# Mixture-of-experts stage: row tiles of 128 in place of 256

## The edit

ST goes from 256 to 128. The number of tiles NST goes from 39 to 71, the rows that they hold from 9984 to 9088. Each tile has one gather and one scatter in place of two, one second product of 24 matmuls in place of two, and a first product of 48 matmuls of 128 columns in place of 256. A PSUM bank now holds four blocks of hidden columns, so a tile has NQ = 2 handovers of four blocks in place of 4 of two; the banks, GELU's buffer and the output bank are doubled over two tiles, which come to as many as before. VectorE splits the first half of tile j+1, copies the transposed rows of j+2, and then splits the second half.

```diff
-ST = 256
+ST = 128
-NSC = NSP * ST // P
+NSC = NSP
+        MQ = 512 // ST
+        NQ = MC // MQ
 # TensorE
 def rows_t(j, par, jh):
-                            for s_ in range(2):
-                                last = T.transpose(dst[:, w, c, s_ * P:(s_ + 1) * P], xgat[:, par, s_, w * D + c * P:w * D + (c + 1) * P], idf)
+                            last = T.transpose(dst[:, w, c, :], xgat[:, par, w * D + c * P:w * D + (c + 1) * P], idf)
 def hidden(j, par, e):
-                    for q in range(4):
-                        pe.wait_ge(sem("gelu_done"), 4 * j + q + 1)
-                        for m in (2 * q, 2 * q + 1):
+                    for q in range(NQ):
+                        pe.wait_ge(sem("gelu_done"), NQ * j + q + 1)
+                        for v in range(MQ):
+                            m = MQ * q + v
...
-                                    last = T.matmul(ps[:, H1 + q, (m % 2) * ST:(m % 2 + 1) * ST], lw, xsT[:, par, w, c, :],
+                                    last = T.matmul(ps[:, H1 + NQ * par + q, v * ST:(v + 1) * ST], lw, xsT[:, par, w, c, :],
 def project(j, par, e):
-                    for s_ in range(2):
-                        pe.wait_ge(sem("ey_done"), 2 * j + s_ + 1)
...
+                    pe.wait_ge(sem("ey_done"), j + 1)
+                    for m in range(MC):
+                        if m % MQ == 0:
+                            pe.wait_ge(sem("hlo_ready"), NQ * j + m // MQ + 1 + 2 * NQ)
...
+                                last = T.matmul(ps[:, YB2[par], 0:D], hid[:, par, w, m * ST:(m + 1) * ST], rw,
 # ScalarE
-                    for q in range(4):
-                        act.wait_ge(sem("eh_ps"), 4 * j + q + 1)
-                        for v in range(2):
-                            last = A.activation(gel[:, q, v * ST:(v + 1) * ST], ps[:, 1 + q, v * ST:(v + 1) * ST], ACT.Gelu,
+                    for q in range(NQ):
+                        act.wait_ge(sem("eh_ps"), NQ * j + q + 1)
+                        for v in range(MQ):
+                            last = A.activation(gel[:, NQ * par + q, v * ST:(v + 1) * ST], ps[:, 1 + NQ * par + q, v * ST:(v + 1) * ST], ACT.Gelu,
 # VectorE
-                        split(j + 1, 1 - u)
+                        split(j + 1, 1 - u, 0)
                         rows_t(j + 2, u)
-                        V_.tensor_copy(gather_now[:, u], cols(gidx, j + 4)).then_inc(sem("gidx_ready"), 1)
+                        next_index(j + 4, u)
+                        split(j + 1, 1 - u, 1)
                         output(j, u, expert_of(j))
                         take_gates(j + 2, u, expert_of(j + 2))
 # GpSimd
 def scatter(j, par):
-                    for s_ in range(2):
-                        n = 2 * j + s_
-                        hold(pool, "ey_out", n + 1)
-                        hold(pool, "scattered", 16 * n)
...
+                    hold(pool, "ey_out", j + 1)
+                    hold(pool, "scattered", 16 * j)
```

More of the change, by code:

```diff
@@ L224, in build @@
         xsT = ra.take([2, 2, KC, ST], F16)
+        ra.take([2 * KC * ST])
         rxn = area[:, xsT0:xsT0 + GT * D].rearrange("p (t d) -> p t d", t=GT)
@@ L247, in build @@
         exf, exi = ra.take([NSP]), ra.take([NSP]).bitcast(I32)
[L249 to L255, removed]
+        gather_now, scatter_now = ra.take([2]).bitcast(I32), ra.take([2]).bitcast(I32)
+        gcur = ra.take([2])
+        xgat = area[:, 4 * M:4 * M + 2 * (ROWW // 2)].bitcast(F16).rearrange("p (a n) -> p a n", a=2)
+        xgf = area[:, 4 * M:4 * M + 2 * (ROWW // 2)].rearrange("p (a n) -> p a n", a=2)
+        yb = area[:, 0:2 * D].rearrange("p (a n) -> p a n", a=2)
         xall = X[:].rearrange("p t d -> p (t d)")
-        hid = xall[:, 0:4096].bitcast(F16).rearrange("p (a w n) -> p a w n", a=2, w=2)
+        hid = xall[:, 0:2048].bitcast(F16).rearrange("p (a w n) -> p a w n", a=2, w=2)
         gel = xall[:, 4096:6144].rearrange("p (q n) -> p q n", q=4)
@@ L343, in _ @@
             sp.dma_start(b2t, eb2.partition_broadcast(P)).then_inc(sem("b2_in"), 16)
-            sp.wait_ge(sem("scattered"), 16 * 2 * NST)
+            sp.wait_ge(sem("scattered"), 16 * NST)
         KV_DMAS, PREP_DMAS = 4, 4
@@ L698, in rows_t @@
                 def rows_t(j, par, jh):
-                    pe.wait_ge(sem(("gathered_even", "gathered_odd")[par]), 32 * (jh + 1))
+                    pe.wait_ge(sem(("gathered_even", "gathered_odd")[par]), 16 * (jh + 1))
                     pe.wait_ge(sem("xsT_ready"), j + 1)
-                    dst = ps[:, XTB, :].bitcast(F16).rearrange("p (w c n) -> p w c n", w=2, c=KC)
+                    dst = ps[:, XTB, 0:ST * KC].bitcast(F16).rearrange("p (w c n) -> p w c n", w=2, c=KC)
                     for w in range(2):
                         for c in range(KC):
-                            for s_ in range(2):
-                                last = T.transpose(dst[:, w, c, s_ * P:(s_ + 1) * P], xgat[:, par, s_, w * D + c * P:w * D + (c + 1) * P], idf)
+                            last = T.transpose(dst[:, w, c, :], xgat[:, par, w * D + c * P:w * D + (c + 1) * P], idf)
                     last.then_inc(sem("xsT_ps"), 1)
@@ L723, in project @@
                 def project(j, par, e):
-                    for s_ in range(2):
-                        pe.wait_ge(sem("ey_done"), 2 * j + s_ + 1)
[L726 to L735, removed]
+                    pe.wait_ge(sem("ey_done"), j + 1)
+                    n = 0
+                    for m in range(MC):
+                        if m % MQ == 0:
+                            pe.wait_ge(sem("hlo_ready"), NQ * j + m // MQ + 1 + 2 * NQ)
+                        for a, w in ((0, 0), (0, 1), (1, 0)):
+                            rw = WE[:, bass.ds(e, 1), 4 * M + a * 2 * M + m * D:4 * M + a * 2 * M + (m + 1) * D].rearrange("p a n -> p (a n)")
+                            last = T.matmul(ps[:, YB2[par], 0:D], hid[:, par, w, m * ST:(m + 1) * ST], rw,
+                                            start=n == 0, stop=n == 3 * MC - 1)
+                            n += 1
+                    last.then_inc(sem("ey_ps"), 1)
                 rows_t(0, 0, 0)
@@ L935, in experts, with gelu @@
                 act.wait_ge(sem("ex_ready"), 1)
-                def gelu(j):
+                def gelu(j, par):
                     e = act.value_load(exi[0:1, j:j + 1] if isinstance(j, int) else exi[0:1, bass.ds(j, 1)], min_val=0, max_val=E - 1)
-                    for q in range(4):
-                        act.wait_ge(sem("eh_ps"), 4 * j + q + 1)
-                        act.wait_ge(sem("hlo_ready"), 4 * j + q + 1)
-                        for v in range(2):
-                            last = A.activation(gel[:, q, v * ST:(v + 1) * ST], ps[:, 1 + q, v * ST:(v + 1) * ST], ACT.Gelu,
-                                                bias=b1t[:, bass.ds(e * MC + 2 * q + v, 1)], scale=1.0 / WS)
+                    for q in range(NQ):
+                        act.wait_ge(sem("eh_ps"), NQ * j + q + 1)
+                        act.wait_ge(sem("hlo_ready"), NQ * j + q + 1)
+                        for v in range(MQ):
+                            last = A.activation(gel[:, NQ * par + q, v * ST:(v + 1) * ST], ps[:, 1 + NQ * par + q, v * ST:(v + 1) * ST], ACT.Gelu,
+                                                bias=b1t[:, bass.ds(e * MC + MQ * q + v, 1)], scale=1.0 / WS)
                         last.then_inc(sem("gelu_done"), 1)
-                gelu(0)
+                gelu(0, 0)
                 with act.Fori(0, (NST - 1) // 2) as r:
@@ L949, in experts @@
                     for u in range(2):
-                        gelu(2 * r + u + 1)
-            act.sem_inc(sem("gelu_done"), 4)
+                        gelu(2 * r + u + 1, 1 - u)
+            act.sem_inc(sem("gelu_done"), 2 * NQ)
             act.sem_inc(sem("p_ready"), 2)
@@ L1417, in cols @@
                 def cols(ap, j):
-                    return ap[:, bass.ds(2 * j, 2)]
+                    return ap[:, bass.ds(j, 1)]
                 def rows_t(j, par):
                     dve.wait_ge(sem("xsT_ps"), j + 1)
-                    after(dve, "eh_ps", 4 * j - 4)
-                    V_.tensor_copy(xsT[:, par], ps[:, 0, :].bitcast(F16).rearrange("p (w c n) -> p w c n", w=2, c=KC)).then_inc(sem("xsT_ready"), 1)
+                    after(dve, "eh_ps", NQ * j - NQ)
+                    V_.tensor_copy(xsT[:, par], ps[:, 0, 0:ST * KC].bitcast(F16).rearrange("p (w c n) -> p w c n", w=2, c=KC)).then_inc(sem("xsT_ready"), 1)
@@ L1425, in take_gates @@
                 def take_gates(j, par, e):
-                    after(dve, "ey_out", 2 * j - 2)
-                    V_.tensor_copy(gcur[:, par].unsqueeze(2), xgf[:, par, :, bass.ds(e + D, 1)]).then_inc(sem("gate_ready"), 1)
+                    after(dve, "ey_out", j - 1)
+                    V_.tensor_copy(gcur[:, par:par + 1], xgf[:, par, bass.ds(e + D, 1)]).then_inc(sem("gate_ready"), 1)
                 def expert_of(j):
```

(48 more changed lines are left out.)

## What the kernel has to compute

```
logits = einsum('bsh,eh->bse', x, Wr); probs = softmax(logits)
top_v, top_i = top_k(probs, 2); top_v = top_v / sum(top_v)
out = zeros_like(x)
for e in range(8):
    w_e = sum(where(top_i == e, top_v, 0.0))
    h = gelu(einsum('bsh,mh->bsm', x, W1[e]) + b1[e])      # 256 -> 1024
    y = einsum('bsm,hm->bsh', h, W2[e]) + b2[e]            # 1024 -> 256
    out = out + y * w_e
x = x + tanh(g_ffn[1]) * out
```

## Baseline

| | |
|---|---|
| median of 3 runs | 1331.06 us (1328.75 to 1333.96) |
| span of the profiled execution | 1330.2 us |
| PE (TensorE matmul) busy | 1048.7 us, 79% |
| DVE (VectorE) busy | 957.1 us, 72% |
| POOL (GpSimd) busy | 657.8 us, 49% |
| ACT (ScalarE) busy | 580.4 us, 44% |
| first product, L718 | 1872 matmuls, 216.1 us busy |
| second product, L732 | 1872 matmuls, 210.6 us busy |
| chain that ended last | PE 55%, DVE 26%; L718 16%, L732 15% of the span |

### Its profile

One profiled execution on the slowest core, in us unless ns is written; L12 is line 12 of the kernel. 1 busy time (PEld: TensorE's weight loads), 2 busy tenths in 40 slices (PEclk: granted clock), 3 DMA queues, 4 the chain that ended last, 5 costly groups with the idle time before them and its releaser, 6 DMA issues.

```text
span 1330.2 us, 29717 instructions
## 1 busy us (share of the span) xinstructions
PE 1048.7 (79%) x9299; PEld 730.5 (55%) x9300; DVE 957.1 (72%) x2053; ACT 580.4 (44%) x995; POOL 657.8 (49%) x504
## 2 busy tenths in 40 slices
PE   7778999855655666899998532159999999999996
PEld 3334554433333442444554332148888888888886
DVE  4787887848888868678885588946666666666664
ACT  2434545527876973455545256013333323232321
POOL 4345565634644544466554456334444444445444
PEclk9678999877766886899998855569999999999999
DMA  7000000012111100000000076022222222222231
GB/s 249 1 0 1 2 0 0 1 49 101 38 43 47 48 1 1 1 1 2 1 0 1 33 237 236 4 65 37 43 42 48 46 43 48 48 48 45 44 47 16
DMA packets 49038, 57.19 MB, mean 43 GB/s; under 512 B 10626, under 2 KB 43780, under 8 KB 48852
## 3 DMA queue, kind: packets, MB, share of 16 engines
q0 software_dynamic: 15168, 19.50, 8.9%
q1 hardware_dynamic: 28436, 28.55, 6.7%
q10 hardware_dynamic: 5376, 8.39, 1.8%
HBM read 39.50 MB, written 18.74 MB: 44 GB/s over the span
## 4 chain that ended last, share of the span: by engine, by line
PE 55%; DVE 26%; issue 7%; ACT 6%; POOL 3%; DMA 1%; DVEq 1%; SPq 0%; POOLq 0%; ACTq 0%
PE ps L718 16%; PE ps L732 15%; DVE WE L1053 4%; DVE area L1100 4%; PE ps L489 3%; PE ps L435 2%; PE ps L503 2%; PE ps L486 2%; PE ps L487 2%; PE ps L488 2%; PE ps L469 2%; PE ps L706 1%; ACT WE L855 1%; PE ps L391 1%; DVE WE L1036 1%
## 5 line engine op out<-in xcount | busy, mean ns | idle before, releaser
L943 ACT ACTIVATE X<-ps,b1t 128x256 f32<-128x256 f32 x312 | 130.7, 470 | 341.7 <-PE ps L718 341.7
L1670 POOL DMA_INDIRECT out<-area x78 | 130.6, 1674 | 203.8 <-DMA out<-area 114.4
L718 PE MATMUL ps<-area,WE 128*128 128x256 f16 x1872 | 216.1, 276 | 5.7 <-DVE area L1423 3.4
L732 PE MATMUL ps<-WE,X 128*128 x1872 | 210.6, 273 | 0.0
L1570 POOL TENSOR_TENSOR area<-WE,area 128x512 f16<-128x512 f32 (+1 forms) x112 | 139.6, 1252 | 138.5 <-ACT WE L798 138.1
L718 PEld LDWEIGHTS ps<-area,WE 128*128 x1872 | 183.3, 99 | 35.3 <-issue 11.1
L732 PEld LDWEIGHTS ps<-WE,X 128*128 128x128 f16 x1872 | 181.6, 98 | 20.3
L795 ACT ACTIVATE area<-ps 128x512 f16<-128x512 f32 (+1 forms) x160 | 95.9, 599 | 156.3 <-PE ps L489 156.3
L1053 DVE TENSOR_REDUCE WE<-ps 128x8 bf16<-128x616 f32 x128 | 101.1, 795 | 48.7 <-PE ps L435 48.1
L1442 DVE TENSOR_TENSOR X<-X 128x512 f16<-128x512 f32 x156 | 108.0, 692 | 5.4
L503 PE MATMUL ps<-WE,area 128*128 128x51 f16 (+3 forms) x1920 | 80.8, 189 | 29.3 <-DVE area L1100 24.4
(11 more groups left out here) (217 smaller groups left out, 1992.9 us busy)
## 6 DMA issues: line engine op xcount, KB each, us to landing
area<-ew SPq DMA_DIRECT2D x16, 512.0 KB, 3.7
area<-ew ACTq DMA_DIRECT2D x16, 512.0 KB, 5.5
rows<-area SPq DMA_DIRECT2D x8, 512.0 KB, 3.0
out<-X SPq DMA_DIRECT2D x8, 512.0 KB, 6.1
X<-x SPq DMA_DIRECT2D x3, 1024.0 KB, 11.2
area<-fw SPq DMA_DIRECT2D x2, 1024.0 KB, 11.3
area<-rows,area POOLq DMA_INDIRECT x82, 2.8
out<-area POOLq DMA_INDIRECT x78, 3.8
```

The source lines that it names most:

```text
L718: last = T.matmul(ps[:, H1 + q, (m % 2) * ST:(m % 2 + 1) * ST], lw, xsT[:, par, w, c, :], start=n == 0, stop=n == 5)
L732: last = T.matmul(ps[:, YB2[s_], 0:D], hid[:, par, w, m * ST + s_ * P:m * ST + (s_ + 1) * P], rw, start=n == 0, stop=n == 3 * MC - 1)
L943: last = A.activation(gel[:, q, v * ST:(v + 1) * ST], ps[:, 1 + q, v * ST:(v + 1) * ST], ACT.Gelu, bias=b1t[:, bass.ds(e * MC + 2 * q + v, ...
L1670: G.indirect_dma_start(out, bass.IndirectOffsetOnAxis(ap=scatter_now[:, par, s_:s_ + 1], axis=0), yb[:, par, s_, :], None, bounds_check=B ...
```

## Timing with the edit

Change in run time: +11.6%.

| | before | after |
|---|---|---|
| median | 1330.8 us (4 runs) | 1485.26 us (4 runs, 1478.29 to 1487.98) |
| ratio | | 1.1156, 95% interval 1.1122 to 1.119 |
| profiled span | 1330.2 us | 1485.6 us |
| first matmul of the stage's first product | 880.2 us | 877.8 us |
| last matmul begins | 1319.5 us | 1476.5 us |

What follows compares the result with a forecast made beforehand. TensorE was taken to bound the experts' stage: 402 us of tiles plus 14 us idle make about 416 us for 433, 17 us less. With 5 us less at the end, the kernel takes 1309 us, range 1290 to 1330.

Steps and rivals of the forecast that it cites:

- The step of a matmul of 128 columns: Experts' first product on TensorE: a matmul of 128 columns steps every 58 ns, where 256 columns take about 110 ns.
- The idle time between tiles: TensorE's issue idle time in the experts' stage, 7.3 us over 19 loop rounds, doubles to 14 us with 35.
- The work of the array: Experts' stage on TensorE: 52 x 58 ns + 24 x 110 ns = 5.7 us a tile, 402 us for 71.
- The end: After TensorE stops, 10 us before the program does: one scatter to a tile instead of two saves 5 us.
- The thin margin: Experts' stage: VectorE at somewhat over 4 us and scatters every 4.7 us should fit in a tile's 5.8 us.
- the strongest way to the other side: Per-tile weight loads, register work, handshakes don't shrink or scatters exceed 5.8 us: 6.3 us tiles, kernel 1340 us; slower, chance 0.11.

## Review

### Why the prediction was wrong

Predicted were 1309 us, in a range of 1290 to 1330 us; the kernel took 1485.26 us, 1.1156 times the time before.

**The main cause.** TensorE's sequencer, the part that runs register instructions and hands matmuls on to the array, bounds the new tile, and not the array itself. The weights' address depends on an expert's number that is known only at run time, so each new address costs a register instruction on TensorE's own sequencer: 48 per tile, for 256 rows and for 128 alike, one every 124 ns or, with other register work between, 130 ns on average, or 6.2 us, and two reads of the number from SBUF, 1.5 us. With 256 rows these 8 us were hidden behind 11.1 us of matmuls. With 128 rows the array needs 5.5 us, the tile takes 8.5 us, and there are 71 of them. With fixed addresses in both products and no reads, and nothing else changed, the kernel with 128 rows took 1279.54 us, 206 us less; the same edit in the kernel with 256 rows gave 1323.77 us, 7 us less than its 1330.33 us.

**The step of a matmul of 128 columns: this was the term that failed.** I took it from transposes of 128 columns (56 ns) and added 2 ns for "matmuls that also take the expert from a register". The transposes have fixed addresses. Measured were (4.35 - 0.227) / 47 = 88 ns, 1.5 us per tile more, or about half of the 2.8 us by which a tile of 8.5 us missed the forecast's 5.7 us. The array does reach 56 ns: with fixed addresses 48 matmuls took 2.85 us. They also took 2.85 us when the address came from a register but was computed once per product; so the price is the instruction that computes an address, not the operand. The Trainium skill, TensorE: Matmul & The Clock Gate, "Wait — 56ns, not 53.3ns?", gives 55.6 ns from start to start for 128 columns at full clock; the 56 ns of the run with fixed addresses agree.

**The idle time between tiles was undersized.** I read 7.3 us of idle time put down to issue as a cost of the loop's rounds and doubled it to 14 us. In the same row of the kernel after (the weight loads of the first product) it was 92.3 us, and before the matmuls themselves 73.7 us, 0.94 to 1.4 us at nearly every tile. It is the time of the two reads of the expert's number, and in each second tile of the loop's branch, which the array sees once the sequencer is no longer ahead: taking the number from the loop's round counter by register arithmetic, without a read, removed the gap and gave 1384.55 us, about 101 us less, with all waits between the engines left in. A small idle time before was not a small piece of work; it was what was left uncovered of a large one: 2.1 us of branch and reads in each round, behind 17 matmuls of 109 ns that had been handed on. In the kernel after only 5 or 6 matmuls are left to begin at that place.

**The work of the array was right.** I forecast 5.7 us per tile and 402 us for 71; with the sequencer free a tile took 5.52 us, 392 us in all, for 10.9 us and 426 us of the same edit with 256 rows. Fewer padded rows are worth the 34 us between these, if nothing else limits. Those two kernels differ by 44 us; 8 us of the rest is that the first product began earlier (870.5 for 878.5 us), which no run here explains.

**The end.** I gave 5 us for one scatter less. From the start of the last matmul to the end of the program were 10.7 us before and 9.1 us after, so 1.6 us of difference.

**The thin margin was not where I put it.** I feared the scatters, each of which waits for the one before at 4.7 us. They came 8.7 us apart in the changed kernel, and even at 5.52 us a tile they held up no matmul. That weight loads, register work or handshakes of a tile don't shrink with it stood in the prediction as the strongest way to the other side, at 6.3 us a tile and 1340 us. The register work was the one of the three that bound, but no price had been read for it, and the tile took 8.5 us: the sequencer's instructions are left out of the busy times and show only in the view of one line, where 46 ns each can be read, and 130 ns from one start to the next.

**What stays open.** What fills the rest of the 124 ns beside the 46 ns that an address instruction is shown to run isn't known, nor what stops the sequencer at 17 matmuls ahead: both are readings of the traces, and no run varied them. With the address instructions of the first product alone taken away a tile took 6.02 us, not the 5.52 us of the array. The 17 matmuls account for that in size: with the transposes and the second product behind them they are 3.8 us of the array's work, and the sequencer's work until the next tile is 4.0 us, or 4.5 us where a round of the loop ends.

### What to carry to other kernels

Count TensorE's instruction stream as a resource with a price per tile: an address computed from a run-time value costs the same for a matmul of 128 columns as for one of 256, and it is hidden only while the matmuls of a tile last longer than the addresses and loads of that tile. Before a tile is halved, read the start-to-start time of the register instructions in the trace and add them up; if the sum comes near the new tile's matmul time, compute fewer distinct addresses (reuse one for several matmuls) or load the number once before making tiles smaller. A small "issue" idle time on a full engine can mean that the sequencer is barely hidden, as it did here, and not that it is cheap: look at what the sequencer does in that time, and at how many matmuls have still to begin when it starts.

### What the runs showed of the hardware that was not expected

- An address instruction on TensorE's sequencer is shown with 46 ns, but the next one begins 124 ns later as a rule (120 ns is the shortest distance in any run), whether one matmul or three stand between; with one before every matmul the step is 134 ns on average, longer than the 109 ns that 256 columns take.
- The sequencer was not seen further than 17 matmuls ahead of the array. Where it has nothing to compute for a group of matmuls, exactly 17 of them had still to begin when it took up the next instruction behind the group: in the kernel before at the end of each round, and with fixed addresses behind the first products of 128 and of 256 columns and at the end of each round, in every case between 905 and 1250 us. That is 1.9 us of cover at 109 ns a matmul, and 0.95 us at 56 ns.
- A matmul whose weight address is held in a register that was computed earlier costs the array nothing: 56 ns a step at 128 columns, as with a fixed address.
- Reading the expert's number from SBUF took about 300 ns for the load and about 0.8 us with its register work and check (1112.9 to 1113.7 us from one to the next); two per tile filled 1.5 us.
- The granted clock stayed at 1.00, the 2.4 GHz level, in most of the changed kernel's stage (1100 to 1200 us, with TensorE busy 85.81%), though a gap of about 1 us stood before every tile. Where it was lower, 0.90 to 0.95 over 50 or 100 us, as many matmuls began per us.
- The sequencer's reads go on beside the array's work. The Trainium skill, Advanced Engine Details and Errata, "Sequencer Loop", has control instructions executed in microcode while engine instructions wait in a queue; the trace of the kernel before agrees, with reads of the expert's number from 1112.9 to 1114.3 us while matmuls handed on earlier still ran.
